# Attention and mixture-of-experts layer: fixed DRAM regions for the experts, 39 routed tiles, results scattered by token number

### What is the reference?

```python
x = x + attention(layernorm(x))            # 16 heads of 8, softmax over 1024 keys
h = layernorm(x)
expert = argmax(h @ router)                # 8 experts, top 1
g = sigmoid(max(h @ router)) * h
routed = (silu(g @ w1[expert]) * (g @ w3[expert])) @ w2[expert]     # hidden size 352
shared = (silu(h @ ws1) * (h @ ws3)) @ ws2
out = x + shared + routed
```

### What does the change do?

Each expert gets a fixed region of 4096 rows in DRAM, with 128 rows between two regions. A row is 576 bytes: 512 of features and 64 that hold the token's number. A token's row no longer depends on how many tiles the other experts fill. The first 17 routed tiles are full ones, made of tokens of the first 24 token tiles; the other 22 take what is left of both phases. SyncE reads a tile's base row from a table and loads it into a ring of eight buffers; GpSimd scatters each result by the token number in its row into `routed`, from a ring of six; SyncE then loads `routed` in eight plain DMAs. The regions are cleared in 13 DMAs during attention (19.4 MB in place of 3.0). Some positions in the stream move.

```diff
-SLOTS = tuple(len(tiles) + E - 1 for tiles in PHASES)          # 31, 15
-NT = sum(SLOTS)                                                # 46
+FULL_TILES = -(-(len(PHASES[0]) * P - E * (P - 1)) // P)        # 17
+NT = T + E - 1                                                 # 39
+SLOTS = FULL_TILES, NT - FULL_TILES                            # 17, 22
+REGION = T * P
+REGIONS = E * REGION + (E - 1) * P
+ROW = D + 16
+X_RING, Y_RING = 8, 6
+CLEARS = 13
+CLEAR = -(-(REGIONS // P) // CLEARS)
...
-PROJECT = {12: NCH - 2, 15: NCH - 1}
-TURN2 = {19: NCH - 2, 22: NCH - 1}
-ROUTE = {20: NCH - 2, 23: NCH - 1}
-CHOOSE_LAST, GATE_LAST, COUNT_LAST, PLACE_LAST, ROWS_LAST, TABLE_LAST = 25, 26, 27, 29, 31, 33
+PROJECT = {12: NCH - 2, 14: NCH - 1}
+TURN2 = {17: NCH - 2, 20: NCH - 1}
+ROUTE = {18: NCH - 2, 21: NCH - 1}
+CHOOSE_LAST, GATE_LAST, COUNT_LAST, PLACE_LAST, TABLE_LAST = 22, 23, 24, 25, 27
...
# SyncE, in attention: clears
-                    if b < 2:
+                    if b * NG + g < CLEARS:
                         clear_rows(b * NG + g)
...
# SyncE, after attention
-            for arrived, first, n, tiles in zip(scattered, FIRST_SLOT, SLOTS, PHASES):
-                sp.wait_ge(arrived, 16 * len(tiles))
-                for j in range(first, first + n):
-                    load_sorted(j)
-                    if j >= LAG:
-                        store_y(j - LAG)
-            for j in range(NT - LAG, NT):
-                store_y(j)
+            def load_slot(j):
+                if j in FIRST_SLOT:
+                    phase = FIRST_SLOT.index(j)
+                    sp.wait_ge(scattered[phase], 16 * len(PHASES[phase]))
+                    sp.wait_ge(table_ready, phase + 1)
+                base = sp.value_load(tile_base[0:1, j:j + 1], min_val=0, max_val=REGIONS - P)
+                if j >= X_RING:
+                    i = j - X_RING
+                    sp.wait_ge(y_stored[i % Y_RING], 16 * (i // Y_RING + 1))
+                sp.dma_start(xs_sb[:, j % X_RING, :], x_region[bass.ds(base, P), :]).then_inc(xs_loaded[j % X_RING], 16)
+            for j in range(NT):
+                load_slot(j)
+            for r in range(Y_RING):
+                sp.wait_ge(y_stored[r], 16 * len(range(r, NT, Y_RING)))
+            routed_tiles = routed[0:T * P, :].rearrange("(t p) d -> p t d", p=P)
+            for k, tiles in enumerate(FINAL_PARTS):
+                sp.dma_start(gathered[:, tiles, :], routed_tiles[:, tiles, :]).then_inc(gathered_in[k], 16)
...
# GpSimd, after the scatters of the last 8 token tiles
-            def gather(t, slots):
-                pool.indirect_dma_start(out=gathered[:, t, :], out_offset=None, in_=y_sorted[0:slots * P, :],
-                                        in_offset=bass.IndirectOffsetOnAxis(ap=row[:, t:t + 1], axis=0)
-                                        ).then_inc(gathered_in[t // 4], 16)
-            for tiles, slots in zip(PHASES, (SLOTS[0], NT)):
-                pool.wait_ge(y_stored[0], 16 * ((slots + 1) // 2))
-                pool.wait_ge(y_stored[1], 16 * (slots // 2))
-                for t in tiles:
-                    gather(t, slots)
+            for j in range(NT):
+                pool.wait_ge(y_copied, j + 1)
+                pool.indirect_dma_start(out=routed, out_offset=bass.IndirectOffsetOnAxis(
+                    ap=slot_ids[:, j % X_RING, :], axis=0), in_=y_sb[:, j % Y_RING, :], in_offset=None,
+                    bounds_check=T * P - 1, oob_is_err=False
+                    ).then_inc(y_stored[j % Y_RING], 16)
...
# ScalarE, keeping a routed output
-                if j >= 2:
-                    act.wait_ge(y_stored[j % 2], 16 * (j // 2))
+                if j >= Y_RING:
+                    act.wait_ge(y_stored[j % Y_RING], 16 * (j // Y_RING))
...
# VectorE, second phase
                 if u == PLACE_LAST:
-                    expert_rows(1)
-                if u == ROWS_LAST:
                     token_rows(1)
                 if u == TABLE_LAST:
-                    tile_table(1)
+                    open_tiles()
```

More of the change, by code:

```diff
@@ L51 @@
 PHASES = range(0, EARLY * CT), range(EARLY * CT, T)
-SLOTS = tuple(len(tiles) + E - 1 for tiles in PHASES)
-FIRST_SLOT = 0, SLOTS[0]
-NT = sum(SLOTS)
+FULL_TILES = -(-(len(PHASES[0]) * P - E * (P - 1)) // P)
+NT = T + E - 1
+SLOTS = FULL_TILES, NT - FULL_TILES
+FIRST_SLOT = 0, FULL_TILES
+REGION = T * P
[4 more added lines that the diff above has]
+CLEAR = -(-(REGIONS // P) // CLEARS)
 INVERT_AT = {(b + 1) * NG * STEPS + 5: b for b in range(B - 1)}
@@ L85 @@
 FINAL_FROM = AT["shared", S_FIRST + S_MIDDLE] + 1
-LAG = 5
+CONSTS = 9
 def preln_attention_moe_kernel(nc, x_in, w_q, w_k, w_v, w_o, router, w1, w3, w2, ws1, ws3, ws2, out):
@@ L100, in preln_attention_moe_kernel @@
     o_invs = nc.dram_tensor("o_invs", (B, 2, H, CH), F32, kind="Internal").ap()
-    x_sorted = nc.dram_tensor("x_sorted", (NT * P, D), F32, kind="Internal").ap()
-    y_sorted = nc.dram_tensor("y_sorted", (NT * P, D), F32, kind="Internal").ap()
+    x_region = nc.dram_tensor("x_region", (REGIONS, ROW), F32, kind="Internal").ap()
+    routed = nc.dram_tensor("routed", (T * P, D), F32, kind="Internal").ap()
     with ExitStack() as ctx:
@@ L117, in preln_attention_moe_kernel @@
         xn = sb("xn", [P, T, D], F32)
-        attn = sb("attn", [P, T, D], F32)
-        xnT = attn[:].rearrange("p t d -> p (t d)")
+        attn = sb("attn", [P, T * ROW], F32)
+        xnT = attn[:, 0:T * D]
         v_tok = sb("v_tok", [P, T, D], F32)
@@ L154, in preln_attention_moe_kernel @@
         x2nT = sb("x2nT", [P, T * P], F32)
-        gated = attn
+        row_ids = attn[:].rearrange("p (t n) -> p t n", n=ROW)
+        gated = row_ids[:, :, 0:D]
         gathered = k_aug[:].rearrange("p a h s -> p (a h s)").bitcast(F32)[:, 0:T * P].rearrange(
@@ L164, in preln_attention_moe_kernel @@
         xT_sb = piece(0, P)
-        xs_sb = piece(2 * P, P)
-        y_sb = piece(4 * P, P)
-        silu_sb = piece(6 * P, FC * P)
+        silu_sb = piece(2 * P, FC * P)
         w13_copy = q_aug[:].rearrange("p a h s -> p (a h s)").bitcast(F32)[:, 0:2 * 2 * F].rearrange(
             "p (r n) -> p r n", r=2)
-        gT_sb = piece(6 * P + 2 * FC * P + 2 * F, FC * P, 3)
-        zeros = sb("zeros", [P, P], F32)
+        gT_sb = piece(2 * P + 2 * FC * P, FC * P, 3)
+        y_sb = piece(2 * P + 5 * FC * P, P, Y_RING)
+        xs_sb = piece(2 * P + 5 * FC * P + Y_RING * P, ROW, X_RING)
+        slot_ids = xs_sb[:, :, D:D + 1].bitcast(mybir.dt.int32)
+        blank = sb("blank", [P, ROW], F32)
+        zeros = blank[:, 0:P]
         not_before = sb("not_before", [P, P], BF16)
@@ L183, in preln_attention_moe_kernel @@
         counts = sb("counts", [P, (n_early + 1) * E], F32)
-        place = sb("place", [P, n_early * E], F32)
-        n_tiles = sb("n_tiles", [P, E], F32)
-        last_tile = sb("last_tile", [P, E], F32)
+        place = sb("place", [P, T * E], F32)
+        n_tiles = sb("n_tiles", [1, E], F32)
+        last_tile = sb("last_tile", [1, E], F32)
+        seen = sb("seen", [1, E], F32)
+        used = sb("used", [1, E + 1], F32)
+        jump = sb("jump", [1, E], F32)
         first_row = sb("first_row", [P, E], F32)
-        tile_cmp = sb("tile_cmp", [1, SLOTS[0], E], F32)
-        tile_sum = sb("tile_sum", [1, SLOTS[0]], F32)
+        tile_cmp = sb("tile_cmp", [1, max(SLOTS), E], F32)
+        tile_sum = sb("tile_sum", [1, max(SLOTS)], F32)
         tile_expert = sb("tile_expert", [1, NT], mybir.dt.int32)
+        tile_base = sb("tile_base", [1, NT], mybir.dt.int32)
         row_f = sb("row_f", [P, T], F32)
@@ L282, in preln_attention_moe_kernel @@
         zero_rows = sem("zero_rows")
+        counts_free = sem("counts_free")
+        ids_made = sem("ids_made")
         stats2_done = sem("stats2_done")
@@ L304, in preln_attention_moe_kernel @@
         scattered = [sem(f"scattered{i}") for i in range(2)]
-        xs_loaded = [sem(f"xs_loaded{i}") for i in range(2)]
+        xs_loaded = [sem(f"xs_loaded{i}") for i in range(X_RING)]
         xsT_psum = sem("xsT_psum")
@@ L315, in preln_attention_moe_kernel @@
         y_copied = sem("y_copied")
-        y_stored = [sem(f"y_stored{i}") for i in range(2)]
+        y_stored = [sem(f"y_stored{i}") for i in range(Y_RING)]
         gathered_in = [sem(f"gathered_in{i}") for i in range(len(FINAL_PARTS))]
@@ L467, in _ @@
             sp.dma_start(w2_v[tail:P, E, FC - 1, :], ws2[(FC - 1) * P:F, :]).then_inc(ffn_w_loaded, 16)
-            x_blocks = x_sorted.rearrange("(j p) d -> p j d", p=P)
+            x_blocks = x_region.rearrange("(j p) d -> p j d", p=P)
             def clear_rows(k):
[L472 to L475, removed]
+                blocks = slice(k * CLEAR, min((k + 1) * CLEAR, REGIONS // P))
+                sp.dma_start(x_blocks[:, blocks, :], blank[:].rearrange("p (o d) -> p o d", o=1).broadcast_to(
+                    [P, blocks.stop - blocks.start, ROW])).then_inc(zero_rows, 16)
             def move_half(half):
```

(108 more changed lines are left out.)

### What does the profiler show before the change?

One profiled execution on the slowest core, in us unless ns is written; L12 is line 12 of the kernel. 1 busy time (PEld: TensorE's weight loads), 2 busy tenths in 40 slices (PEclk: granted clock), 3 DMA queues, 4 the chain that ended last, 5 costly groups with the idle time before them and its releaser, 6 DMA issues.

```text
span 871.2 us, 20759 instructions
## 1 busy us (share of the span) xinstructions
PE 831.9 (95%) x8034; PEld 363.4 (42%) x8034; DVE 725.5 (83%) x935; ACT 681.9 (78%) x1339; POOL 184.5 (21%) x360
## 2 busy tenths in 40 slices
PE   6898999999999999999999999999999999999997
PEld 4433222222222322222332222233223299999997
DVE  6799999999999899999989999999993045555545
ACT  3485999999998899999789999988999932444442
POOL 5165000000014000000310000041006705030175
PEclk9899999999999999999999999999999999999999
DMA  5653930202222030223202021300000120022235
GB/s 148 128 136 99 262 63 5 59 24 42 61 62 59 5 60 5 59 46 72 43 4 43 5 42 23 81 7 5 6 5 27 56 65 2 25 87 65 72 101 149
DMA packets 60401, 50.27 MB, mean 58 GB/s; under 512 B 11952, under 2 KB 49936, under 8 KB 60304
## 3 DMA queue, kind: packets, MB, share of 16 engines
q1 hardware_dynamic: 58088, 44.55, 21.6%
q0 software_dynamic: 2048, 4.20, 1.7%
q10 hardware_dynamic: 168, 0.20, 0.1%
HBM read 29.38 MB, written 19.14 MB: 56 GB/s over the span
## 4 chain that ended last, share of the span: by engine, by line
PE 45%; DVE 29%; issue 12%; ACT 6%; POOL 5%; DMA 2%; SPq 1%; ACTq 0%; POOLq 0%; DVEq 0%
DVE neg_max L1269 25%; PE ps L1023 15%; PE ps L968 12%; PE ps L1148 5%; ACT probs L797 3%; POOL k_aug L710 3%; PE ps L1158 3%; PE ps L1135 3%; PE ps L954 2%; PE ps L901 2%; POOL v_aug L595 1%; ACT o_rows L841 1%; PE ps L1051 1%; PE ps L906 1%; PE ps L1033 1%
## 5 line engine op out<-in xcount | busy, mean ns | idle before, releaser
L1269 DVE TENSOR_REDUCE neg_max<-ps 128x1 f32<-128x1024 f32 x512 | 586.8, 1214 | 16.3 <-PE ps L954 15.3
L797 ACT ACTIVATE probs<-ps 128x512 f32<-128x512 f32 x1024 | 554.1, 597 | 34.9 <-PE ps L968 21.9
L1023 PE MATMUL ps<-probs,v_aug 128*32 128x256 f32 x4096 | 327.0, 391 | 12.4 <-ACT o_rows L841 5.8
L954 PE MATMUL ps<-k_aug,q_aug 48*128 48x512 bf16 x1024 | 306.6, 383 | 5.3 <-DVE neg_max L1269 3.5
L968 PE MATMUL ps<-q_aug,k_aug 51*128 51x512 bf16 x1024 | 306.2, 382 | 1.8 <-DVE max_parts L1291 1.0
L1023 PEld LDWEIGHTS ps<-probs,v_aug 128*32 128x32 f32 x4096 | 81.0, 107 | 221.2 <-issue 118.0
L968 PEld LDWEIGHTS ps<-q_aug,k_aug 51*128 51x128 bf16 x1024 | 61.0, 93 | 205.9 <-ACT probs L797 174.3
L1449 DVE TENSOR_TENSOR probs<-probs,ps 128x384 f32<-128x384 f32 x78 | 43.2, 554 | 95.3 <-ACT probs L855 39.8
L855 ACT ACTIVATE probs<-ps 128x384 f32<-128x384 f32 x78 | 38.2, 491 | 56.3 <-PE ps L1135 39.0
L1148 PE MATMUL ps<-probs,q_aug 128*128 128x128 f32 x552 | 69.4, 276 | 1.2 <-DVE q_aug L1462 1.2
L954 PEld LDWEIGHTS ps<-k_aug,q_aug 48*128 48x128 bf16 x1024 | 57.5, 94 | 26.9 <-DVE neg_max L1269 23.3
(11 more groups left out here) (125 smaller groups left out, 431.2 us busy)
## 6 DMA issues: line engine op xcount, KB each, us to landing
q_parts<-probs SPq DMA_DIRECT2D x24, 128.0 KB, 2.3
k_parts<-probs SPq DMA_DIRECT2D x24, 128.0 KB, 2.4
probs<-x_sorted SPq DMA_DIRECT2D x46, 64.0 KB
y_sorted<-probs SPq DMA_DIRECT2D x46, 64.0 KB
q_aug<-q_parts SPq DMA_DIRECT2D x30, 96.0 KB
k_aug<-k_parts SPq DMA_DIRECT2D x30, 96.0 KB
w<-L_ffn_w_eDF SPq DMA_DIRECT2D x2, 1408.0 KB, 8.1
x_sorted<-zeros SPq DMA_DIRECT2D x7, 384.0 KB, 2.8
```

The lines of the kernel that those rows point to most:

```text
L797: act.activation(probs[:, n % 2, head_at(n, p), :], ps[:, ring_bank("scores", n, p), :], ACT.Exp).then_inc(exp_done, 1)
L954: mm = pe.matmul(ps[:, tr_bank(w) + half, :], q_aug[rows, g % NG, pair, t * P:(t + 1) * P], k_aug[rows, g % NG, pair, half * CH:(half + 1) ...
L1023: mm = pe.matmul(ps[32 * j:32 * j + 32, ACC, queries], v_aug[:, g % 2, t, j, :], probs[:, n % 2, j, queries], start=(t == 0 and part == 0) ...
L1269: dve.tensor_reduce(neg_max[:, w // UNITS % 2, u:u + 1], ps[:, tr_bank(w):tr_bank(w) + 2, :], mybir.AxisListType.XY, ALU.max, negate=True) ...
```

### How fast was the old version?

| what | before |
|---|---|
| median of 3 runs | 871.96 us (871.58 to 876.83) |
| profiled execution | 873.11 us, span 871.2 us |
| PE busy, whole span | 831.9 us (95%) |
| DVE / ACT / POOL busy | 725.5 / 681.9 / 184.5 us |
| PE busy, 800 to 820 us | 20.00 of 20 us |
| PE busy, 860 to 872 us | 6.10 of 12 us |
| written to HBM | 19.14 MB |

### What was predicted before the run?

TensorE was taken to set the pace after attention: 871.9 - 14.8 (tiles) + 6.8 (ring) + 2.1 (turn) + 2.7 (adds) + 0.5 (clears) = 869.2 us, taken as 868, range 857 to 875.

### What happened to the run time?

New time over old: 1.0041, so close to no change.

| what | before | after |
|---|---|---|
| median of 20 runs each, same chip | 873.85 us (871.58 to 884.5) | 877.2 us (874.03 to 885.06) |
| ratio | | 1.0041 (95% interval 1.0024 to 1.0059) |
| profiled execution | 873.11 us, span 871.2 us | 874.25 us, span 871.9 us |
| TensorE busy | 831.9 us | 821.3 us |

The kernel became 0.4% slower, though TensorE is busy for 10.6 us less.

A forecast was written before the change was run, and what follows sets the result against it.

The forecast's parts named there:

- Seven tiles of 2.12 us are saved: TensorE's tile stream after attention: seven routed tiles fewer remove 7 x 2.12 = 14.8 us from the path setting the end.
- The turn costs 2.1 us: Position 17, two earlier: TensorE gets there about 731.6 us, GpSimd ends the normalised rows at 733.76; 2.1 us lost.
- The ring of input buffers costs 6.8 us: Position 31: routed tile 8's load waits for result 0's scatter, behind eight token scatters; TensorE stalls about 6.8 us, once.
- The adds cost 2.7 us: First routed add: a scatter and a load now precede it; VectorE waits some 4.6 us, TensorE loses 2.7 us.
- The estimated latencies were called too long, and the sum was shaded from 869.2 to 868: Whole sum: estimated latencies were said to be at their upper side, so 868 us was taken for 869.2.
- The clears cost 0.5 us, and might cost over 10: During attention: 0.5 us charged; if clears delay head stores and row loads, about 884 us; chance of slower overall 0.09.
- The base was 871.9 us: Time of the kernel before the change, from which the sum starts: 871.9 us.

### Why the prediction missed

The forecast was 868 us, in a range of 857 to 875; the kernel takes 877.2 us and is 0.4% slower. The main cause of that outcome: four new waits of TensorE in its stream of tiles after attention. It waited for the normalised rows at the second turn, for a weight copy behind VectorE's second tile table, for the load of routed tile 8, and for VectorE at the first add of the routed results. In the profiled execution two of them were followed by a stretch at low clock, and together they gave back 16.05 us, more than the 14.84 us of the seven tiles that were removed. With the turn and the adds two positions later, the table spread over seven positions and 14 input buffers in place of 8, and everything else of the change in place, the kernel took 859.84 us, at 0.9852 of the kernel before.

The step that failed is the price of these waits. The sum had three of them, at their idle time alone, for 2.1 + 6.8 + 2.7 = 11.6 us. The turn was mis-sized most, by 3.25 us; the adds by 1.2 us in the trace and about 2.7 us by the times; and no term charged the low clock.

- **Seven tiles of 2.12 us are saved: held.** A routed tile still takes 2.12 us, and with the waits gone the median is 12.9 us under that of the kernel before. TensorE's busy time fell by only 10.6 us, mainly as work behind two of the waits ran slower.
- **The turn costs 2.1 us: right mechanism, wrong size; it cost 5.35 us.** This is the term that was furthest off. The normalised rows were assumed ready at 733.76 us, as before. But the second projection had moved to position 14, where VectorE prepares the first one's roots for GpSimd. The sum counted its time on TensorE and not what it does to the rows: VectorE reached the product of that position 0.96 us later (727.32 in place of 726.36), as TensorE's projection now lay ahead of it, then did the addition of the projection first (0.60 us), and GpSimd could start at 729.80 in place of 728.25. The rows came at 735.3 us. TensorE, idle for 3.54 us, then ran its next hidden layer in 2.32 us in place of 1.50. With the turn two positions later the kernel took 0.63% less.
- **The ring of input buffers costs 6.8 us: right mechanism, and right to the tenth by luck.** It was forecast that tile 8 comes 19.5 us after position 25 began, and it did. But the rows and the eight token scatters took 4.2 and 10.9 us in place of 3.5 and 10.2, and the scatter of result 0 and the load 2.5 and 1.9 us in place of 3.3 and 2.5: the errors cancelled. With the table spread out of the way, TensorE waited 6.00 us for tile 8. In the kernel after it waited 1.56 us and lost 2.02, as it got there late.
- **No term for the second tile table: a wait that was missed, though it changed the total little.** Before, VectorE did the routing work of the last 8 token tiles in positions 29, 31 and 33, with 5, 4 and 3 operations; the diff makes that 4 operations in position 25 and 14 in position 27. The fourteen took 3.9 us, the next weight copy came behind them, and TensorE lost 4.65 us: 2.78 us idle, the rest at low clock. Table and ring together cost 4.65 + 2.02 = 6.67 us, almost the forecast 6.8. With the table alone spread out the time didn't fall, and with 14 buffers alone it fell by 0.21%, which is within the noise. With both it fell by 0.73%.
- **The adds cost 2.7 us: 3.86 us in the trace, about 5.4 us by the times.** The chain was right: scatter, then load, with VectorE waiting in order. Its start was misread: the forecast took the first add before the change to come 1.6 us after the last result was kept, but that was the last result but one, and the add had come 0.43 us before the last. So VectorE waited 6.36 us in place of 4.6. Behind it TensorE was idle for 3.62 us, and in three of the five traces with this wait its clock was low afterwards, though not in the profiled execution of the kernel after. With the adds two positions later the time fell by 0.62%.
- **The estimated latencies were called too long, and the sum was shaded from 869.2 to 868: wrong way.** The scatter of a result and the load behind it were indeed shorter than put in, but what was missing was larger: the slow stretch behind a wait, about 1.8 us at the turn (5.35 - 3.54) and 1.9 us at the table (4.65 - 2.78).
- **The clears cost 0.5 us, and might cost over 10: no cost shows in attention.** TensorE was busy 489.40 us of the 500 us from 100 to 600, against 489.48, and its stream began at 699.75 us, against 699.35.
- **The base was 871.9 us, from three runs.** The median of 20 runs of the kernel before is 873.85 us; 1.9 us of the miss is this, and no step of the sum.

Turn, adds, shading and base make 7.5 to 9.0 us of the 9.2 between 868 and 877.2.

By the trace of the profiled execution the kernel lost only 0.7 us of span; the medians differ by 3.35 us. The profiled execution was the second fastest of 20 (spans 871.9 to 882.8, median 874.25): in it TensorE came out of the last wait at full clock, where three of four other traces with the same wait did not. A smaller part lies outside the span: executions of the kernel after are 1.8 to 3.7 us longer than their spans, by the median 2.35 us, those of the kernel before 1.9 us. What that is wasn't settled.

### What carries over to other kernels?

Where one engine walks a fixed list of positions, moving a small task by one or two positions is a change of its own: list, for each task that moves, what is ahead of it in the same position on its own engine, and what the paced engine needs from that engine next. A wait that ends at a fixed time hides earlier waits, so taking one of two away may show nothing; try them together before you call either harmless. And charge a wait of about 3 us on TensorE at more than its length: of 15 waits of 2.77 to 3.64 us in six traces, 11 had a slow stretch behind them.

### What did the runs show of the hardware?

- Behind waits of nearly the same length the clock fell in some executions and not in others. A hidden layer takes 1.50 us at full clock, 1.58 right behind a wait. After 2.77 or 2.78 us it took 1.58, 2.70, 2.90 and 2.90 us in four traces; after 3.45 to 3.64 us at the adds 1.58, 1.58, 2.35, 2.40 and 2.90 us in five. After 3.54 to 3.56 us at the turn it took 1.98 to 2.77 us, slow in all five. The Trainium skill ("TensorE: Matmul & The Clock Gate", section "What's actually happening") says that the point at which the clock rises under load varies from run to run. These spreads are of the same kind, but no run here shows whether they have the same reason.
- In the kernel after the granted clock was 1.00 during the waits of 3.54 and 2.78 us, which ended at 735.46 and 770.31 us; it was 0.50 from 737 and from 771 us, and 1.00 again from 740 and from 774 us.
- Each of VectorE's table operations on one partition took 0.15 to 0.41 us, and fourteen in a row 3.9 us, for 8 to 256 elements each.
- VectorE's copy of 128 x 704 took 1.80 us (before) and 1.82 us (after) where it ran beside GpSimd's multiplication of 128 x 1024, and 0.51 to 0.53 us in the positions next to it.
- 16 MB more written in 576-byte rows during attention, at a DMA share of 0.32, slowed neither TensorE nor VectorE.
- At the end, SyncE's eight loads of 256 KB and, from 858.77 us, its stores of the same size moved 298 GB/s from 855 to 860 us and 325 GB/s from 860 to 865 us.
